# Vector negates and splits the row maxima in place of GpSimd, in a fused attention and quantized feed-forward layer on 8 cores, with seven pairs of weight buffers from the output projection on and four raw value buffers

## The chip, the cores and the metric

The kernel runs on all 8 cores of one Trainium2 chip, every core with its own share of the tokens and no traffic between cores. The metric is the device time in microseconds (us) of the slowest core. Engines are named as in the profile: PE is TensorE (PEld its weight loads), DVE is Vector, ACT is Scalar, POOL is GpSimd, and SP is the engine whose queue issues the DMAs.

## The reference, cut to what matters

```python
x = L0_attn_x                                  # (4, 512, 1024) f32, 32 heads of 32
h = layernorm(x)
q, k, v = h @ Wq.T + bq, h @ Wk.T + bk, h @ Wv.T + bv        # per head, causal softmax
x = x + softmax(mask(q @ k.T / sqrt(32))) @ v @ Wo.T + bo
h = layernorm(x)
e = norm(h, axis=-1)
w_l = dequant_kbit(qweight, lut4, 4)           # (1024, 1024), 4-bit codes through a table per row
w_h = dequant_kbit(qweight, lut8, 8)
x = x + where(e > 64, h @ w_h.T, h @ w_l.T) + bias
```

The 8-bit branch is skipped at run time where no token needs it, as here.

## The kernel before, in words

**Tiling.** A core takes one batch and two of its four token tiles of 128 as its own (queries, output, feed-forward) and computes keys and values for all four. Products have f32 accuracy by splitting: each operand is a rounded part (`hi`) and a rest (`lo`), and a product is three matmuls (hi·hi, hi·lo, lo·hi). ACT makes `hi` (`split_hi`, L623 and L628), DVE or POOL makes `lo` (`split_lo`, L377).

**Weights** come in chunks of 128x1024. Chunks 0 and 1 are Q and K of head group 0, 2 to 9 are the value projection, 10 to 23 are Q and K of groups 1 to 7, 24 to 31 the output projection (`WO_CHUNK` = 24), and 32 to 39 the feed-forward (`F_CHUNK` = 32; these are slices of the dequantized matrix `ffn_w` in SBUF). A chunk is loaded by SP into one of two raw buffers (`w_raw`, L405), then split into one of three pairs (`w_hi`, `w_lo`, `RING` = 3). `split_hi(n)` waits on `w_used` until PE is through with chunk n - 3. The raw chunks 29 to 31 have buffers of their own in `late`.

**Stages.** LayerNorm and transposes of x; Q and K of group 0; values in all eight PSUM banks, which ACT then empties (L685); Q of group 1 and the scores of head 0; K of group 1. After that come 37 slots (`SLOTS`), numbered 0 to 36, one head a slot up to 31. Slot s holds on PE: scores of head s + 1 (L1111 to L1114), the transpose of the maxima of head s (L1155), half of 12 projection matmuls, every second slot the product with the values (L1142), the turned scores of head s (L1125 to L1128), the other half of the matmuls, and transposes of dequantized weights (L1170), finished heads (L1160) and groups (L1165). Projections end in slot 22.

**One head's chain.** DVE takes the row maxima (L801, L802; `maximum(s)`). POOL negates them and splits the result into two columns of `max_cols` (`negative(s)`, L541 and L543). PE turns the columns, ACT copies them into two rows of the operand `stack` (L696), PE computes the turned scores with the maximum already subtracted, ACT takes the exponential (L726). `maximum(s + 1)` stands at the start of slot s in DVE's program, and `negative(s + 1)` in slot s on POOL behind that slot's table leaves.

**Dequantization.** Eight tiles, 12 DVE operations each (`dequantize`: masks L829, lowest bit L838, selects L816), fed by eight linear leaves a tile from ACT (L649) and POOL (L528). DVE does `DQ_BEFORE` = 34 of the 96 before slot 0 and 7 in four slots after that. Leaves and splits are placed by tables: `leaves_of_chunk`, `leaves_of_slot`, `chunk_of_slot` (an even slot s splits chunk 14 + s/2, up to chunk 26, on ACT ahead of that slot's exponential).

**SP's queue** is in order. In slot 23 it issues, behind the 12 transfers of `stack(7)`, the transfers of `load_late`: two tiles of x, two broadcast rows (`bo`, `fbias`) and raw chunks 29 to 31.

**Output projection.** A step (kt, t) is six matmuls with 512 columns (L1229) for weight chunk 24 + kt and own tile t. Three steps (0..2, 1) stand in slots 26, 28 and 30, three (0..2, 0) in slots 32 to 34, and ten behind the slots; the last weight transposes stand behind (7, 0). Then per tile: residual sum and statistics on DVE, six short POOL operations for the reciprocal root (L518 to L523), `x1_normalize` on DVE (L780), transposes, `hi` on ACT (L746), `lo` on DVE (L982), and 16 feed-forward steps. POOL adds the bias into the kept rows (L610).

## Time and profile before

| | us |
|---|---|
| median of 3 runs (lowest, highest) | 324.35 (322.66, 324.83) |
| the profiled execution: its own time | 322.99 |
| its span, slowest core | 321.1 |
| spans of the 8 cores | 316.5 to 321.1 |

The time of an execution is 1.9 us more than the span of its slowest core. Busy time is the union of an engine's instructions. In the timeline a row may hold several instructions of one form (x6); the brackets at its end give the idle time before it and who ended it. Core 0 is shown unless a row's group says otherwise.

### The profile page before, as it was taken

To read this page: it belongs to the slowest core of one execution; us is meant where nothing else is said; L and a number is where in the kernel's file an instruction comes from. 1 tells how busy PE (TensorE), PEld (TensorE's weight loads), DVE (VectorE), ACT (ScalarE), POOL (GpSimd) and SP (SyncE) were. 2 spreads that over 40 slices of the span, in tenths; PEclk is the share of its full clock that TensorE was granted. 3 is DMA by queue.
4 is the path that set the end of the run, shared out by engine and by line. 5 is a ranking of instruction groups with operands and counts; after the bars stand their busy time and mean duration, and the time that the engine had idled before them with its cause. 6 is when DMAs were issued, how large, how long until landed. Compare 5 with 4: busy or idle time off the path is not lost.

```text
span 321.1 us, 4437 instructions; the slowest of 8 cores (316.5 to 321.1 us)
## 1 busy us (share of the span) xinstructions
PE 269.7 (84%) x1593; PEld 211.6 (66%) x1593; DVE 230.9 (72%) x301; ACT 165.0 (51%) x217; POOL 140.6 (44%) x167
## 2 busy tenths in 40 slices
...
GB/s 196 223 66 133 139 162 117 140 22 109 76 65 134 144 84 196 10 123 166 28 162 91 131 158 45 200 37 147 264 301 27 0 0 2 0 0 0 2 58 80
DMA packets 16386, 32.42 MB, mean 101 GB/s; under 512 B 7652, under 2 KB 7652, under 8 KB 16360
## 3 DMA queue, kind: packets, MB, share of 16 engines
...
q14 instruction: 11, 0.09, 0.1%
...
## 4 chain that ended last, share of the span: by engine, by line
PE 25%; DVE 13%; POOL 10%; issue 7%; ACT 7%; SPq 4%; DMA 3%; DVEq 0%; POOLq 0%; ACTq 0%
PE score_ps L1229 6%; SPq L421 4%; PE pv_ps L1142 4%; PE k_ps L1093 4%; POOL look L528 3%; POOL max_cols L541 3%; DMA w_raw<-w_chunks 3%; DVE w_lo L377 2%; POOL w_lo L377 2%; PE q_ps L1229 2%; DVE look L816 2%; PE q_ps L1093 2%; DVE row_max L802 2%; PE k_ps L1229 2%; POOL max_cols L543 1%
## 5 line engine op out<-in xcount | busy, mean ns | idle before, releaser
L528 POOL TENSOR_SCALAR look<-low_bit,lut_diff,lut 128x1024 f32<-128x1024 f32 x30 | 49.1, 1642 | 52.8 <-DVE look L816 28.8
L541 POOL TENSOR_SCALAR max_cols<-row_max 128x2 fp32r<-128x2 f32 x32 | 28.2, 880 | 62.6 <-DVE row_max L802 62.6
L816 DVE COPY_PREDICATED look<-masks,look 128x1024 int32<-128x1024 uint16 x32 | 45.0, 1406 | 12.8 <-POOL look L528 9.5
L623 ACT ACTIVATE w_hi<-w_raw 128x1024 fp32r<-128x1024 f32 x29 | 30.6, 1057 | 24.1 <-DMA w_raw<-w_chunks 20.0
L816 DVE COPY_PREDICATED ffn_w<-masks,look 128x1024 int32<-128x1024 uint16 x24 | 38.0, 1581 | 0.6
L726 ACT ACTIVATE probs<-st_ps 128x768 f32<-128x768 f32 x32 | 26.0, 811 | 11.6 <-PE st_ps L1128 11.3
L649 ACT ACTIVATE look<-low_bit,lut,lut_diff 128x1024 f32<-128x1024 f32 x22 | 27.2, 1238 | 8.3 <-DVE ffn_w L816 8.0
L1093 PE MATMUL k_ps<-xT_hi,w_hi 128*128 128x512 f32 (+1 forms) x72 | 28.4, 395 | 1.3 <-POOL w_lo L377 1.3
L829 DVE TENSOR_TENSOR masks<-words,places 128x1024 uint16<-128x1024 uint16 x32 | 28.4, 903 | 0.1
L1142 PE MATMUL pv_ps<-probs,values 128*33 128x256 f32 (+1 forms) x256 | 27.3, 362 | 1.1 <-ACT probs L726 1.1
L377 POOL TENSOR_TENSOR w_lo<-w_raw,w_hi 128x1024 fp32r<-128x1024 f32 x10 | 24.8, 2481 | 7.3 <-ACT w_hi L623 5.4
L377 DVE TENSOR_TENSOR w_lo<-w_raw,w_hi 128x1024 fp32r<-128x1024 f32 x19 | 23.7, 1246 | 5.8 <-ACT w_hi L623 5.8
L1093 PE MATMUL q_ps<-xT_hi,w_hi 128*128 128x256 f32 x64 | 21.9, 343 | 7.0 <-ACT values L685 4.5
L801 DVE TENSOR_REDUCE row_max<-score_ps 128x1 f32<-128x256 f32 x32 | 13.4, 419 | 19.5 <-PE score_ps L1114 19.5
L1093 PE MATMUL k_ps<-xT_hi,w_lo 128*128 128x512 f32 (+1 forms) x72 | 26.6, 370 | 0.0
L1093 PE MATMUL k_ps<-xT_lo,w_hi 128*128 128x512 f32 (+1 forms) x72 | 26.6, 369 | 0.0
L696 ACT ACTIVATE stack<-tr_ps 4x256 fp32r<-4x256 f32 x32 | 12.1, 377 | 25.8 <-PE tr_ps L1155 25.6
L1142 PEld LDWEIGHTS pv_ps<-probs,values 128*33 128x33 f32 x256 | 14.7, 121 | 12.4 <-issue 4.6
L1155 PE MATMUL tr_ps<-identr,max_cols 128*100 128x128 f32 x64 | 12.5, 279 | 12.0 <-POOL max_cols L543 4.1
L802 DVE TENSOR_REDUCE row_max<-score_ps 128x1 f32<-128x512 f32 x32 | 21.8, 682 | 0.0
L1125 PE MATMUL st_ps<-stack 100*128 100x128 f32 (+1 forms) x128 | 21.5, 292 | 0.0
L1093 PE MATMUL q_ps<-xT_lo,w_hi 128*128 128x256 f32 x64 | 20.0, 312 | 0.0
...
## 6 DMA issues: line engine op xcount, KB each, us to landing
w_raw<-w_chunks SPq DMA_DIRECT2D x29, 512.0 KB, 4.0
...
ffn_w<-x SPq DMA_DIRECT2D x4, 512.0 KB, 4.6
late<-w_chunks SPq DMA_DIRECT2D x3, 512.0 KB, 12.3
late<-x SPq DMA_DIRECT2D x2, 512.0 KB, 4.2
...
late<-bo SPq DMA_DIRECT2D x1, 512.0 KB, 5.7
```

Source lines behind the costliest of these rows:

```text
L377: eng.tensor_tensor(lo, raw, hi, ALU.subtract).then_inc(w_lo_done[by_vector(n)], 1)
L528: pool.tensor_scalar(look_buffer(o, LEAF_TO[j]).bitcast(F32), low_bit[:, :], lut_diff[:, o, j:j + 1], lut[:, o, 2 * j:2 * j + 1], ALU.mult ...
L541: pool.tensor_scalar(hi, row_max[par][:, :], -1.0, None, ALU.mult).then_inc(neg_max_hi, 1)
L623: act.activation(w_hi[n % RING][:, :], raw_chunk(n), ACT.Copy).then_inc(w_hi_done, 1)
L649: act.activation(look_buffer(o, LEAF_TO[j]).bitcast(F32), low_bit[:, :], ACT.Identity, bias=lut[:, o, 2 * j:2 * j + 1], scale=lut_diff[:, ...
L726: act.activation(probs[s % PROBS][:, :], st_ps[:, 0:6 * P], ACT.Exp, scale=SCALE)\
L802: dve.tensor_reduce(row_max[par][:, 1:2], score_ps[:, 512:1024], AXIS.X, ALU.max).then_inc(max_done, 1)
L816: dve.copy_predicated(dst, masks[plane][:, :], src).then_inc(dq_done, 1)
L829: dve.tensor_tensor(masks[plane][:, :].rearrange("p (s h) -> p s h", s=SPAN), halves.unsqueeze(1).to_broadcast([P, SPAN, D // SPAN]), plac ...
L1093: return pe.matmul(proj_bank(n % 2)[:, t0:t1], w[:, kt * P:(kt + 1) * P], xt[:, kt, t0:t1], start=start, stop=(i == STEPS - 1 and t1 == (Q ...
L1142: mm = pe.matmul(pv_ps[rows, q0:QN], values[:, tile, 2 * pair + place, :], probs[(2 * pair + place) % PROBS][:, at:at + QN - q0], start=(i ...
L1229: mm = pe.matmul(banks[OUT_BANKS[2 * t + half]], a[:, kt, tokens], w[:, half * 512:(half + 1) * 512], start=(kt == 0 and part == 0), stop= ...
```

## The change

- **Maxima.** `negative(s)` is gone from POOL. Its two operations (negate 128x2, and the rest of the split) stand in `maximum(s)` on DVE, directly behind the two reductions, each waiting for the one before.
- **Pairs.** From chunk 24 on there are seven pairs (`PAIRS_LATE`): the three old ones, one over `qk_parts`, two over `xT_hi`, one over a stack. `split_hi` of chunks 27 to 30 waits until those are free; later chunks wait for chunk n - 7.
- **Raw buffers.** Value chunks have four raw buffers (`V_RAWS`) over the attention output, and leave `w_raw` to chunks 10 and 11, which are loaded ahead. Chunks 29 to 31 use `w_raw` like the others; chunks 27 to 30 are loaded and split in slots 24 to 30 (`chunk_of_slot` up to 31), and `load_late` loses its three chunks. `late` moves over `xT_lo` and the turned x1 over the stacks.
- **Stack rows.** The constant rows of `stack` come by two POOL DMAs at the start, and two copies of 4x3072 (L673) go from ACT.
- **Dequantization.** 30 operations before slot 0 and 8 in four slots; the leaves that stood behind `split_hi(8)` and `split_hi(10)` stand behind 9 and 11, and ACT's share of the last ones between the fourth and fifth of the eight value copies.
- **Output projection.** Tile 0 goes first, in the banks of `q_ps` and `k_ps`: (0..4, 0) in slots 23, 25, 27, 29, 31; (0, 1) in 32; (5, 0), (1, 1) in 33; (2, 1), (6, 0) in 35; behind the slots (3, 1), (7, 0), the last weight transposes and (4..7, 1).
- **Feed-forward.** Seven chunks are split ahead, tile 0's steps come first and tile 1's transposes stand behind the fifth of them; the split of chunk 30 goes to DVE and that of 28 to POOL; POOL adds the bias after tile 1's `lo`.

```diff
+V_RAWS = 4
...
-RAW_LAST = F_CHUNK - 3
+PAIRS_LATE = RING + 4
...
-DQ_BEFORE = DQ_FIRST * DQ_OPS - 2
+DQ_BEFORE = DQ_FIRST * DQ_OPS - 6
...
-DQ_FOUR_SLOTS = 7
+DQ_FOUR_SLOTS = 8
...
     n = SLOT_CHUNK + s // 2
-    return n if s % 2 == 0 and n < WO_CHUNK + RING else None
+    return n if s % 2 == 0 and n < F_CHUNK else None
...
-    first = {3: (0, 0, 4), 5: (0, 4, 8), 7: (1, 0, 4), 8: (1, 4, 8), 10: (2, 0, 4)}
+    first = {3: (0, 0, 4), 5: (0, 4, 8), 7: (1, 0, 4), 9: (1, 4, 8), 11: (2, 0, 4)}
...
-    return V_CHUNK <= n < SLOT_CHUNK - 2 or n >= WO_CHUNK + RING or n > V_CHUNK and n % 2 == 1
+    return V_CHUNK <= n < SLOT_CHUNK - 2 or n >= WO_CHUNK + RING + 2 or n > V_CHUNK and n % 2 == 1
...
-                for n in range(RAW_LAST, F_CHUNK):
-                    sp.dma_start(raw_chunk(n), w_chunks[n]).then_inc(w_last_loaded[n - RAW_LAST], 16)
...
-                if s % 2 == 0 and n < WO_CHUNK + RING:
+                if s % 2 == 0:
                     load_w(n)
...
+            for i in range(2):
+                pool.dma_start(stack_of[i][ROW_MASK:ROWS, :, :],
+                               rows.unsqueeze(1).to_broadcast([ROWS - ROW_MASK, GH, QN + SEQ])).then_inc(rows_set, 16)
...
-                if s + 1 < HEADS:
-                    negative(s + 1)
...
+            pool.wait_ge(x_lo_done, 2 * (TILES + OWN))
             for t in range(OWN):
...
+                if n >= WO_CHUNK + PAIRS_LATE:
+                    act.wait_ge(w_used, n - PAIRS_LATE + 1)
+                elif n == WO_CHUNK + RING:
+
+                    for pair in range(2):
+                        act.wait_ge(stacked[pair], GROUPS * 6 * 16)
+                elif n in (WO_CHUNK + RING + 1, WO_CHUNK + RING + 2):
+
+                    act.wait_ge(w_used, WO_CHUNK)
+                elif n == WO_CHUNK + RING + 3:
+
+                    act.wait_ge(st_done, (GROUPS - 1) * GH)
...
             for b in EVACUATE:
+                if b == EVACUATE[TILES]:
+
+                    for o, j in leaves_of_chunk(QK_CHUNK + 3):
+                        if leaf_engine(o, j) == BY_SCALAR:
+                            leaf(o, j)
...
                 dve.wait_ge(scores_done, s + 1)
-                if s >= 2:
-
-                    dve.wait_ge(neg_max_done, s - 1)
                 dve.tensor_reduce(row_max[par][:, 0:1], score_ps[:, 0:QN], AXIS.X, ALU.max)
                 dve.tensor_reduce(row_max[par][:, 1:2], score_ps[:, 512:1024], AXIS.X, ALU.max).then_inc(max_done, 1)
...
+                if s >= 2:
+
+                    dve.wait_ge(tr_fill, turned("max", s - 2))
+                hi = max_cols[par][:, :, ROW_MAX]
+                dve.wait_ge(max_done, s + 1)
+                dve.tensor_scalar(hi, row_max[par][:, :], -1.0, None, ALU.mult).then_inc(neg_max_hi, 1)
+                dve.wait_ge(neg_max_hi, s + 1)
+                dve.tensor_tensor(max_cols[par][:, :, ROW_MAX + 1], row_max[par][:, :], hi.bitcast(F32), ALU.add)\
+                    .then_inc(neg_max_done, 1)
...
-            early = {HEADS - 2 * (RING - kt): (kt, OWN - 1) for kt in range(RING)}
-            early.update({HEADS + kt: (kt, 0) for kt in range(RING)})
+            early = {HEADS - 9: [(0, 0)], HEADS - 7: [(1, 0)], HEADS - 5: [(2, 0)], HEADS - 3: [(3, 0)],
+                     HEADS - 1: [(4, 0)], HEADS: [(0, 1)], HEADS + 1: [(5, 0), (1, 1)],
+                     HEADS + 3: [(2, 1), (6, 0)], HEADS + 4: [(3, 1)]}
```

On ACT, at the end of the value projection, this stands in the program before (L623 splits a chunk, L649 is a leaf, L685 empties a value bank):

```order
24 L623 ACTIVATE w_hi<-w_raw 128x1024 x2
25 L649 ACTIVATE ffn_w<-low_bit,lut,lut_diff 128x1024
26 L649 ACTIVATE look<-low_bit,lut,lut_diff 128x1024
27 L623 ACTIVATE w_hi<-w_raw 128x1024
28 L685 ACTIVATE values<-q_ps 128x16x32
29 L685 ACTIVATE values<-k_ps 128x16x32
```

And now (L635, L661 and L696 are those lines in the changed kernel):

```order
22 L635 ACTIVATE w_hi<-w_raw 128x1024 x2
23 L696 ACTIVATE values<-q_ps 128x16x32
24 L696 ACTIVATE values<-k_ps 128x16x32
25 L696 ACTIVATE values<-score_ps 128x16x32 x2
26 L661 ACTIVATE ffn_w<-low_bit,lut,lut_diff 128x1024
27 L661 ACTIVATE look<-low_bit,lut,lut_diff 128x1024
```

The two leaves and the split of chunk 11 no longer stand between the end of the value projection and the first two value copies: the split is ahead of the place where the leaves were, and the leaves are behind four copies.

On SP, around `load_late` in slot 23 (`stack` x12 is group 7's, `late` the late loads), before:

```order
35 L405 DMA w_raw<-w_chunks 128x1024 x2
36 L421 DMA stack<-qk_parts 32x768 x12
37 L429 DMA late<-x 128x1024 x2
38 L430 DMA late<-bo 128x1024
39 L431 DMA late<-fbias 128x1024
40 L433 DMA late<-w_chunks 128x1024 x3
41 L405 DMA w_raw<-w_chunks 128x1024 x2
```

And now:

```order
36 L425 DMA w_raw<-w_chunks 128x1024 x2
37 L441 DMA stack<-qk_parts 32x768 x12
38 L449 DMA late<-x 128x1024 x2
39 L450 DMA late<-bo 128x1024
40 L451 DMA late<-fbias 128x1024
41 L425 DMA w_raw<-w_chunks 128x1024 x5
```

The five loads of the last row are chunks 27 to 31, issued in slots 24 to 30 and behind the slots; before, the last row's two were chunks 27 and 28, which ACT split in slots 32 and 33.

On PE, behind the transposes of the last pair of heads (slot 33), before (`score_ps` is tile 0 of the output here):

```order
938 L1160 MATMUL tr_ps<-ident,pair_out 128x128 x2
939 L1229 MATMUL score_ps<-w_hi,attT_hi 128x512
940 L1229 MATMUL score_ps<-w_lo,attT_hi 128x512
941 L1229 MATMUL score_ps<-w_hi,attT_lo 128x512
942 L1229 MATMUL score_ps<-w_hi,attT_hi 128x512
943 L1229 MATMUL score_ps<-w_lo,attT_hi 128x512
944 L1229 MATMUL score_ps<-w_hi,attT_lo 128x512
```

And now (`q_ps` and `k_ps` are tile 0, `score_ps` tile 1, `xT_hi` a pair of weights laid over x):

```order
946 L1176 MATMUL tr_ps<-ident,pair_out 128x128 x2
947 L1245 MATMUL q_ps<-xT_hi,attT_hi 128x512 x2
948 L1245 MATMUL q_ps<-xT_hi,attT_lo 128x512
949 L1245 MATMUL k_ps<-xT_hi,attT_hi 128x512 x2
950 L1245 MATMUL k_ps<-xT_hi,attT_lo 128x512
951 L1245 MATMUL score_ps<-w_hi,attT_hi 128x512
952 L1245 MATMUL score_ps<-w_lo,attT_hi 128x512
```

Before, this is step (1, 0), with tile 0's steps from (2, 0) to (7, 0) to come; now it is step (5, 0), followed by (1, 1), and tile 0 needs only (6, 0) and (7, 0) more.

## Rows read from the trace of the kernel before

**Rows 1.** The page, busy time by engine.

```profile
PE 269.7 (84%) x1593; PEld 211.6 (66%) x1593; DVE 230.9 (72%) x301; ACT 165.0 (51%) x217; POOL 140.6 (44%) x167
```

**Rows 2.** Stretches of core 0: length, busy PE, PEld, DVE, ACT, POOL, clock, DMA.

```profile
77.70:95.70 18.00, 13.13 (x65) 11.59 (x66) 14.97 (x16) 11.01 (x15) 6.70 (x4) 0.81 0.33 92
95.70:224.00 128.30, 116.17 (x863) 91.60 (x862) 98.56 (x145) 81.79 (x119) 68.96 (x73) 1.00 0.42 111
224.00:245.70 21.70, 17.30 (x107) 12.20 (x105) 16.95 (x24) 9.29 (x14) 12.93 (x14) 0.76 0.82 234
245.70:277.70 32.00, 26.62 (x135) 18.99 (x133) 20.71 (x24) 15.00 (x19) 9.56 (x7) 0.89 0.02 8
277.70:288.70 11.00, 6.43 (x35) 4.79 (x33) 9.04 (x15) 5.46 (x7) 3.39 (x9) 1.00 0.00 0
288.70:315.00 26.30, 25.61 (x104) 19.65 (x105) 14.58 (x17) 8.46 (x11) 6.98 (x5) 0.94 0.06 21
```

**Rows 3.** Timeline, PE and ACT at the end of the value projection.

```profile
82.16 0.55 PE L1093 MATMUL q_ps<-xT_hi,w_hi 128*128 128x256 f32 x1 [4.51 <-ACT values L685]
...
78.22 1.24 ACT L649 ACTIVATE ffn_w<-low_bit,lut,lut_diff 128x1024 f32<-128x1024 f32 x1 [6.80 <-DVE low_bit L838]
...
81.44 0.57 ACT L685 ACTIVATE values<-q_ps 128x512 f32<-128x512 f32 x1
```

**Rows 4.** Groups by line in 95.7 to 224 us (slots 0 to 25).

```profile
L541 POOL TENSOR_SCALAR max_cols<-row_max 128x2 fp32r<-128x2 f32 x27 | 24.5, 906 | 56.4 <-DVE row_max L802 56.4
L816 DVE COPY_PREDICATED look<-masks,look 128x1024 int32<-128x1024 uint16 x14 | 18.8, 1342 | 6.5 <-POOL look L528 4.9 <-ACT look L649 1.1 <-issue 0.2
L829 DVE TENSOR_TENSOR masks<-words,places 128x1024 uint16<-128x1024 uint16 x16 | 15.3, 962 | 0.1
L801 DVE TENSOR_REDUCE row_max<-score_ps 128x1 f32<-128x256 f32 x26 | 10.9, 420 | 16.8 <-PE score_ps L1114 16.8
```

**Rows 5.** Timeline, DVE and POOL in one slot with a projection.

```profile
184.25 0.68 DVE L829 TENSOR_TENSOR masks<-words,places 128x1024 uint16<-128x1024 uint16 x1
185.58 0.18 DVE L933 RECIPROCAL inv_sum<-tr_ps 128x4 f32<-128x4 f32 x1 [0.64 <-PE tr_ps L1160]
185.79 0.29 DVE L938 TENSOR_TENSOR att<-tr_ps,inv_sum 128x128 f32<-128x128 f32 x1
186.00 2.19 DVE L829 TENSOR_TENSOR masks<-words,places 128x1024 uint16<-128x1024 uint16 x1
...
185.24 2.40 POOL L377 TENSOR_TENSOR w_lo<-w_raw,w_hi 128x1024 fp32r<-128x1024 f32 x1
```

**Rows 6.** SP's queue at the late loads, and their time to landing; the last row is core 1.

```profile
226.67 1.07 SPq L429 DMA_DIRECT2D late<-x  x2
228.73 1.76 SPq L433 DMA_DIRECT2D late<-w_chunks  x3
...
late<-w_chunks SPq DMA_DIRECT2D x3, 512.0 KB, 13.8
late<-fbias SPq DMA_DIRECT2D x1, 512.0 KB, 12.0
...
late<-fbias SPq DMA_DIRECT2D x1, 512.0 KB, 8.6
```

**Rows 7.** Timeline, ACT in slot 26 and PE in slot 27.

```profile
225.67 0.38 ACT L696 ACTIVATE stack<-tr_ps 4x256 fp32r<-4x256 f32 x1 [0.51 <-PE tr_ps L1155]
...
233.44 0.66 PE L1125 MATMUL st_ps<-stack 100*128 100x256 f32 x4
```

**Rows 8.** Timeline, PE's waits around the last slots, and tile 1's normalization.

```profile
252.47 0.44 PE L1160 MATMUL tr_ps<-ident,pair_out 128*128 128x128 f32 x2 [1.13 <-ACT stack L696]
...
254.57 2.59 PE L1142 MATMUL pv_ps<-probs,values 128*33 128x256 f32 x16 [1.13 <-ACT probs L726]
...
271.41 0.48 PE L1229 MATMUL score_ps<-w_hi,attT_hi 128*128 128x512 f32 x1 [1.91 <-DVE w_lo L377]
...
290.39 3.22 DVE L780 TENSOR_SCALAR look<-late,ln_mv,ln_rs 128x1024 f32<-128x1024 f32 x1 [0.63 <-POOL ln_rs L523]
```

More of the change, by code:

```diff
@@ L53, with raw_home, raw_uses @@
 CHUNKS = F_CHUNK + KT
-RAW_LAST = F_CHUNK - 3
+PAIRS_LATE = RING + 4
+def raw_home(n):
+    return RAW_RING + (n - V_CHUNK) % V_RAWS if V_CHUNK <= n < V_CHUNK + KT else n % RAW_RING
+def raw_uses(n):
+    return sum(raw_home(i) == raw_home(n) for i in range(n))
 STEPS = 3 * KT
@@ L214, in build @@
         att = [sb(f"att{i}", [P, OWN, P]) for i in range(2)]
+        att_base = (nc.sbuf_base + 31) // 32 * 32
         attT_hi = sb("attT_hi", [P, GROUPS, QN], F32R)
+        early = nc.alloc_sbuf_tensor_at("early", [P, V_RAWS, D], F32, offset=att_base)
         attT_lo = sb("attT_lo", [P, GROUPS, QN], F32R)
+        raws = [w[:, :] for w in w_raw] + [early[:, i] for i in range(V_RAWS)]
         ffn_w = sb("ffn_w", [P, OTILES, KT, P])
@@ L479, in _ @@
                     load_late()
-            for n in range(WO_CHUNK + RING, RAW_LAST):
-                load_w(n)
+            load_w(F_CHUNK - 1)
             for t in range(OWN):
@@ L734, in _ @@
                     split_hi(n)
-            for n in range(WO_CHUNK + 2 * RING, F_CHUNK):
-                split_hi(n)
             for s in (SLOTS, SLOTS + 1):
@@ L747, in _ @@
                                    bank.rearrange("p (k t) -> p k t", k=4), ACT.Copy).then_inc(x_hi_done, 1)
+            for n in range(F_CHUNK, F_CHUNK + 5):
+                split_hi(n)
+            x1_hi(0)
+            for n in range(F_CHUNK + 5, F_CHUNK + 7):
+                split_hi(n)
+            x1_hi(1)
             for t in range(OWN):
```

171 lines of the change are left out of this document (76 added, 95 removed).

## The prediction

> **What bounds the kernel now.** I read the busy shares first, then the stretches, then who ended PE's and DVE's idle time in each. PE is busy 84% of the span, DVE 72%, POOL 44% [rows 1], so PE is the first suspect, but the stretches are not alike [rows 2]. Slots 0 to 25 take 128.3 us, 4.93 a slot; PE is busy 116.2 of it (4.47 a slot), DVE 98.6 (3.79 a slot). Two engines that are both nearly full and wait for each other in every slot bound this stage, PE ahead. In slots 26 to 29 (21.7 us) PE has 4.4 us idle, its mean clock is 0.76, and the DMA engines are 0.82 busy: the late loads fall there. From there to the end of output step (7, 0) at 277.7 us PE is idle 5.4 of 32.0 us, partly because DVE still dequantizes and splits late [rows 8]. Then comes a chain of LayerNorm, 11.0 us, with 26.3 us of feed-forward, in which PE is nearly full. The end of the value projection is a place of its own: PE waits 4.51 us for ACT, and in 77.7 to 95.7 us its clock is 0.81 [rows 2, 3].
>
> **The change, part by part.** The sum is made against the profiled execution, 322.99 us, which lies 0.4% under the median of 324.35 us and inside the three runs.
>
> *End of the value projection: -5.4.* PE's last value product ends at 77.65 us (82.16 - 4.51). ACT starts two leaves at 78.22 us, which had waited for DVE, then a split, and only at 81.44 us the first value copy [rows 3]. Now split and leaves are out of the way and the copy starts as PE ends: 81.44 - 77.7 = 3.7 us less, of which PE keeps a wait of 0.8. PE's work then runs without the long idle ahead of it: in 77.7 to 95.7 us it was busy 13.1 us at a mean clock of 0.81 [rows 2], which at 1.00 would be 2.4 us less. That would be 3.7 + 2.4 = 6.1; but chunk 12 is still split by ACT behind all copies and by POOL (2.40 us, [rows 5]), and I take 0.7 off for it. DVE is not late for the first maximum, as four dequantization steps are no longer ahead of it. Bounds: 3.7 (clock stays low) to 6.1. Cleaner raw loads for the values give nothing: PE waits under 0.5 us in that stage.
>
> *Slots 0 to 25: 0.* On DVE, the two small operations form a chain behind the reductions. The nearest rows are the reciprocal and the product that waits for it, 0.21 us from start to start [rows 5]. Two of these, and 0.03 for the first wait, are 0.45 us a head, 11.7 us in 26 slots. Dequantization gets 52 steps there instead of 45; a step costs 1.23 us on average (the selects near 1.5, the masks 0.96, [rows 4]), so 8.6 us. DVE then has 98.6 + 11.7 + 8.6 = 118.9 of 128.3 us, PE still 116.2. What is gained: POOL's 0.91 us negation with its second half [rows 4] leaves the chain, POOL's queue no longer stands 56 us in wait for maxima, and its leaves come earlier, for which DVE waited 4.9 us. I put these against the rest: two engines at 91 and 93% must wait for each other more than before, and I take 0. Bounds: -7 (PE's pace of 4.66) to +14 (below).
>
> *The load of chunk 27: +11.* SP issues the late loads in slot 26 at 226.67 us, because the 12 stack transfers stand ahead [rows 6]. Now chunk 27 is issued right behind them, where the first late chunk was, at 228.7. `fbias` landed 12.0 us after its issue at 228.25, at 240.3; the three chunks behind it had a median of 13.8 us. So chunk 27 lands near 241.7. ACT wants it in slot 26, after the stack copy of 225.67 [rows 7]: it stands some 15 us, and behind it in its queue are that slot's pair copy, exponential and the next stack copy. PE and DVE go on into slot 27 and stop at its turned scores (233.44) and heads. These come after 241.7 + 1.06 (split) + 0.4 + 0.8 + 1.2 (leaf) + 0.4, that is 245.5, 12 us later; I take 11. In core 1 `fbias` landed in 8.6 us, which would make it 8. Bounds: 0 (it lands in time) to 13. The three chunks that were loaded in this burst are no longer behind it, but what is behind does not delay what is ahead.
>
> *Slots 26 to 29, without that stall: -1.7.* DVE has 17.0 us; with four pairs of small operations (1.8) and a step more (1.2) it has 20.0, and it sets the pace: 21.7 - 20.0. Bounds: -3.5 to +2.
>
> *Slot 30 to (7, 0): -8.5.* Before, 11 output steps stand from slot 30 to (7, 0), now 8; a step is six matmuls, and in the feed-forward 104 took 25.6 us at a clock of 0.94 [rows 2], 0.23 each at 1.00 and 1.4 a step, so 4.2 us of PE's 26.6 are moved behind (7, 0), where PE waited for the LayerNorm. 22.4 remain, with the waits for ACT's copy and exponential, 1.13 each [rows 8]: 24.7. DVE has its last dequantization step in slot 32 instead of behind the last slots, and waits like the 1.91 us for a late `lo` go. The clock of 0.89 should rise with fewer gaps, for which I take 1.2 off: 23.5, against 32.0. Bounds: -11 to -5.
>
> *LayerNorm and feed-forward: -1.5.* The chain from (7, 0) has the same links: statistics, six operations on POOL, normalization, transposes, `hi`, `lo`. Tile 1's statistics no longer stand ahead of tile 0's `lo`, but two splits do; I get 10.0 instead of 11.0. Then 16 steps are 22.4, transposes 1.1, a wait of 1.0 for chunk 39, which gets its pair only when (0, 1) is done, and 1.3 for a lower clock after the idle: 25.8 instead of 26.3. The bias on POOL, which held tile 1's normalization to 3.22 us [rows 8], moves behind; the early steps of tile 0 hide that anyway. Bounds: -4 to +2.
>
> Sum: -5.4 + 0 + 11 - 1.7 - 8.5 - 1.5 = -6.1, so 316.9, and I forecast 317 us. The copies of stack rows (2.8 us each) go from ACT where ACT had waited for loads: nothing.
>
> **The rule that speaks against it.** In [rows 5] a mask operation of 0.68 us takes 2.19 us; it started at 186.00, while POOL's split of 2.40 us ran from 185.24, and ended half a microsecond after it. So DVE operations can stand while POOL works. The Trainium skill (SBUF — State Buffer, "SBUF: two separate sides") has a rule for it: Vector and GpSimd have one pair of ports in common, held for a whole instruction, and a Vector operation with two SBUF inputs wants it when GpSimd reads SBUF. By that rule the trace agrees for the masks, and the added subtraction, which reads `row_max` and `hi`, would stand too. Before, POOL bore such waits off DVE's queue.
>
> **Rivals.**
> - *DVE becomes the bound (slower).* Place: the new pair in `maximum(s)`. POOL waits through DVE's selects and gets its turn in the reductions, just ahead of the pair. If each head waits for the rest of a leaf (1.2) or split (2.4), say 1.1 us, DVE needs 4.57 + 1.1 = 5.67 us a slot where there were 4.93: +0.74 in 30 slots, 22 us over my sum, 339. From a mean wait of 0.75 us on (over 327.6), it decides. For it: the 2.19 us row. Against it: without `max_cols` POOL works under 40% of the slots.
> - *It gives and takes (no change).* A wait of 0.3 to 0.5 us a head: DVE at 4.9 to 5.1 us a slot, +6 over my sum, 323.
> - *Chunk 27 is in time.* Its load overtakes the broadcasts, or the slots before are so much longer that ACT comes later. Then 11 us go: 306. For it: in core 1 the landing was quicker by 3.4 us; against it: SP's order.
> - *The shorter chain pays in every slot.* PE sets the pace with 4.66 us: -7, 310. For it: DVE's idle time before the maxima was 16.8 us, ended by PE's scores [rows 4]; so DVE was early.
>
> **How the numbers follow.** Chances: forecast 0.42 (own range 313 to 321), chunk 27 in time 0.19, PE's pace 0.12, no change 0.18, DVE the bound 0.09. The range 304 to 325 leaves out most of the last and the case that both good rivals hold. A measurement of this kernel tells about 1% from no change, so 321.1 and 327.6 us are the limits. Faster: 0.40 + 0.19 + 0.12 + 0.04 of the fourth, 0.75; within 1%: 0.16; slower: 0.09.
>
> **What would show it.** Right: the first value copy at once after the last value product, and the scores of head 1 near 90 us; DVE busy over 90% of slots 0 to 25 at some 4.9 us a slot; ACT idle for 11 us or more ahead of the split of chunk 27, ended by its load, with PE and DVE idle together; no select behind the slots; (7, 0) some 23.5 us after slot 30 begins. Wrong: no such idle time on ACT, a DVE pair that takes much over 0.45 us, or slots over 5.2 us.

## The result and the profile after

The changed kernel takes 344.52 us (median of 4 runs, 341.24 to 345.74) where the kernel before, on the same chip, takes 323.5 us: a ratio of 1.0606, with a 95% interval of 1.0549 to 1.0664. It is 6% slower. The forecast of 317 us had the sign wrong, and the range of 304 to 325 does not hold the time.

The profiled execution has a span of 343.9 us on its slowest core, core 6 (the others 333.7 to 342.9). All rows of the changed kernel below are of core 6, and those of each run of its slowest core. The busy times of core 6, from the page, answer to [rows 1]:

```profile
PE 272.0 (79%) x1593; PEld 214.4 (62%) x1593; DVE 247.9 (72%) x364; ACT 159.2 (46%) x215; POOL 110.4 (32%) x106
```

No engine is fuller than before. PE has about as much work (272.0 us for 269.7) in a longer span; DVE has 17 us more and the same share. So the engines wait more, and the stretches say where. They answer to [rows 2] and have the same columns (length, busy PE, PEld, DVE, ACT, POOL, clock, DMA); here are the end of the value projection up to the scores of head 1, slots 0 to 25, slots 26 to 29, slot 30 to the end of step (7, 0), and the rest:

```profile
77.70:89.90 12.20, 11.42 (x68) 9.54 (x67) 7.78 (x12) 9.98 (x14) 7.17 (x3) 1.00 0.34 103
89.90:243.20 153.30, 129.45 (x876) 101.15 (x875) 123.09 (x206) 85.86 (x122) 41.05 (x22) 0.92 0.40 103
243.20:279.30 36.10, 18.58 (x107) 14.15 (x106) 22.74 (x34) 11.49 (x17) 11.41 (x6) 0.69 0.41 105
279.30:300.00 20.70, 18.85 (x109) 13.80 (x108) 14.21 (x19) 9.40 (x13) 3.47 (x2) 0.92 0.08 26
300.00:343.90 43.90, 32.40 (x147) 24.73 (x145) 24.87 (x32) 13.24 (x18) 12.01 (x14) 0.96 0.07 26
```

Against [rows 2], slots 0 to 25 are 25.0 us longer (153.3 for 128.3), slots 26 to 29 14.4 us (36.1 for 21.7), slot 30 to (7, 0) is 11.3 us shorter (20.7 for 32.0), and the scores of head 1 begin 5.8 us earlier (89.9 for 95.7). The rest is 43.9 us, where it was 321.1 - 277.7 = 43.4. The sum, -5.8 + 25.0 + 14.4 - 11.3 + 0.5, is the 22.8 us by which the span grew.

In slots 0 to 25 DVE is busy 80% and PE 84%; before, it was 77% and 91%. So DVE isn't full: both wait, PE 23.9 us where it was 12.1, and PE's mean clock is 0.92 where it was 1.00. The groups of that stretch (busy us, mean ns, then idle time just before and who ended it) show DVE's load and PE's new wait:

```profile
L836 DVE COPY_PREDICATED look<-masks,look 128x1024 int32<-128x1024 uint16 x18 | 24.0, 1334 | 3.1 <-POOL look L545 3.0
L397 DVE TENSOR_TENSOR w_lo<-w_raw,w_hi 128x1024 fp32r<-128x1024 f32 x7 | 12.8, 1834 | 0.0
L810 DVE TENSOR_REDUCE row_max<-score_ps 128x1 f32<-128x256 f32 x26 | 10.9, 419 | 20.4 <-PE score_ps L1130 20.4
L821 DVE TENSOR_TENSOR max_cols<-row_max,max_cols 128x2 fp32r<-128x2 f32 x26 | 8.6, 329 | 0.9
L819 DVE TENSOR_SCALAR max_cols<-row_max 128x2 fp32r<-128x2 f32 x26 | 8.4, 322 | 2.7
...
L1127 PE MATMUL score_ps<-stack 98*128 98x256 f32 x26 | 8.7, 335 | 7.7 <-DVE row_max L811 7.7
```

The pair (L819, L821) has a mean of 0.65 us a head, but its median is 0.33: most pairs cost nearly nothing. Three of the 26 hold an operation of over 2 us and one an operation of 1.23 us. An operation that takes much longer than the same one elsewhere is said to stand, and its extra time is called a stand. This is one of them, DVE first and then POOL:

```profile
114.95 0.57 DVE L819 TENSOR_SCALAR max_cols<-row_max 128x2 fp32r<-128x2 f32 x1
115.56 2.31 DVE L821 TENSOR_TENSOR max_cols<-row_max,max_cols 128x2 fp32r<-128x2 f32 x1
...
115.47 2.38 POOL L397 TENSOR_TENSOR w_lo<-w_raw,w_hi 128x1024 fp32r<-128x1024 f32 x1
```

A sum of 128x2 that takes 0.16 us elsewhere ends when POOL's split ends, both at 117.9 us. The splits meet one another too. This is slot 8, which takes 8.3 us where it took 5.5, with the wait that followed on PE:

```profile
134.62 3.38 DVE L397 TENSOR_TENSOR w_lo<-w_raw,w_hi 128x1024 fp32r<-128x1024 f32 x1
137.93 0.74 DVE L803 SCALAR_TENSOR_TENSOR qk_parts<-k_ps,bias,qk_parts 128x512 fp32r<-128x512 f32 x1
138.59 0.41 DVE L810 TENSOR_REDUCE row_max<-score_ps 128x1 f32<-128x256 f32 x1
138.92 0.67 DVE L811 TENSOR_REDUCE row_max<-score_ps 128x1 f32<-128x512 f32 x1
...
134.41 2.52 POOL L397 TENSOR_TENSOR w_lo<-w_raw,w_hi 128x1024 fp32r<-128x1024 f32 x1 [1.11 <-ACT w_hi L635]
...
139.74 0.55 PE L1127 MATMUL score_ps<-stack 98*128 98x256 f32 x1 [3.06 <-DVE row_max L811]
140.09 0.63 PE L1128 MATMUL score_ps<-stack 98*128 98x512 f32 x1
```

DVE's split, 1.22 us where it meets none of POOL's, takes 3.38; the maximum behind it is late, and PE waits 3.06 us for the score bank. The same comes once more in slot 20 (a split of 3.40 us, a wait of 3.04). Behind the wait the clock is at the lower level (granted clock 0.50 from 139.7 to 142.0 us): the matmul of 512 columns takes 0.63 us, 0.40 at the full clock. The slot that lost most is slot 23, with 9.0 us for 4.1; it holds the first early output step, of which more below. POOL did not start its split here in the kernel before; its queue stood at the negation of the next maximum, 56.4 us in all [rows 4], and let the split go only behind it.

### The profile page after: what moved, and what is told of

The parts are those of the page before. It is cut to its first block, busy times and chain, and to the rows that moved or that the text cites. A ratio compares the mean times of both kernels' runs of the same rounds, so it can differ in the third digit from the quotient of the medians.

```text
span 343.9 us, 4407 instructions; the slowest of 8 cores (333.7 to 343.9 us)
## 1 busy us (share of the span) xinstructions
PE 272.0 (79%) x1593; PEld 214.4 (62%) x1593; DVE 247.9 (72%) x364; ACT 159.2 (46%) x215; POOL 110.4 (32%) x106
## 4 chain that ended last, share of the span: by engine, by line
PE 44%; DVE 29%; DMA 7%; ACT 6%; POOL 5%; issue 4%; SPq 3%; DVEq 0%; ACTq 0%; POOLq 0%
PE k_ps L1109 10%; DVE look L836 5%; PE score_ps L1245 4%; DMA w_raw<-w_chunks 4%; DVE w_lo L397 4%; PE score_ps L1206 3%; PE st_ps L1206 3%; PE pv_ps L1158 3%; DVE ffn_w L836 3%; DMA ffn_w<-x 3%; DVE row_max L811 2%; SPq L441 2%; PE q_ps L1245 2%; PE st_ps L1141 2%; DVE max_cols L819 2%
## 5 line engine op out<-in xcount | busy, mean ns | idle before, releaser
L545 POOL TENSOR_SCALAR look<-low_bit,lut_diff,lut 128x1024 f32<-128x1024 f32 x30 | 54.2, 1812 | 167.2 <-DVE look L836 86.7
L836 DVE COPY_PREDICATED look<-masks,look 128x1024 int32<-128x1024 uint16 x32 | 42.8, 1339 | 10.9 <-POOL look L545 10.7
L836 DVE COPY_PREDICATED ffn_w<-masks,look 128x1024 int32<-128x1024 uint16 x24 | 33.6, 1399 | 0.6
L737 ACT ACTIVATE probs<-st_ps 128x768 f32<-128x768 f32 x32 | 25.9, 810 | 17.3 <-PE st_ps L1144 17.0
L810 DVE TENSOR_REDUCE row_max<-score_ps 128x1 f32<-128x256 f32 x32 | 13.4, 419 | 25.9 <-PE score_ps L1130 25.9
L1109 PE MATMUL k_ps<-xT_hi,w_hi 128*128 128x512 f32 (+1 forms) x72 | 30.5, 423 | 1.3 <-POOL w_lo L397 1.3
L661 ACT ACTIVATE look<-low_bit,lut,lut_diff 128x1024 f32<-128x1024 f32 x22 | 27.3, 1239 | 8.2 <-DVE ffn_w L836 8.0
L635 ACT ACTIVATE w_hi<-w_raw 128x1024 fp32r<-128x1024 f32 x20 | 21.2, 1058 | 21.2 <-DMA w_raw<-w_chunks 17.3
L707 ACT ACTIVATE stack<-tr_ps 4x256 fp32r<-4x256 f32 x32 | 12.1, 377 | 38.6 <-PE tr_ps L1171 38.4
L397 POOL TENSOR_TENSOR w_lo<-w_raw,w_hi 128x1024 fp32r<-128x1024 f32 x10 | 25.1, 2513 | 11.3 <-ACT w_hi L635 9.4
L1109 PE MATMUL k_ps<-xT_lo,w_hi 128*128 128x512 f32 (+1 forms) x72 | 28.2, 392 | 0.0
L1109 PE MATMUL k_ps<-xT_hi,w_lo 128*128 128x512 f32 (+1 forms) x72 | 28.2, 391 | 0.0
L849 DVE TENSOR_TENSOR masks<-words,places 128x1024 uint16<-128x1024 uint16 x32 | 26.2, 834 | 0.1
L1158 PE MATMUL pv_ps<-probs,values 128*33 128x256 f32 (+1 forms) x256 | 25.9, 348 | 0.0
L1141 PE MATMUL st_ps<-stack 100*128 100x128 f32 (+1 forms) x128 | 22.8, 304 | 0.0
L1158 PEld LDWEIGHTS pv_ps<-probs,values 128*33 128x33 f32 x256 | 14.1, 117 | 11.6 <-issue 5.1
L1141 PEld LDWEIGHTS st_ps<-stack 100*128 100x128 f32 x128 | 19.0, 208 | 1.0 <-issue 1.0
L1109 PE MATMUL q_ps<-xT_hi,w_lo 128*128 128x256 f32 x64 | 18.9, 295 | 0.0
## 6 DMA issues: line engine op xcount, KB each, us to landing
late<-bo SPq DMA_DIRECT2D x1, 512.0 KB, 10.4
```

Of the source, the lines that this page charges most:

```text
L397: eng.tensor_tensor(lo, raw, hi, ALU.subtract).then_inc(w_lo_done[by_vector(n)], 1)
L545: pool.tensor_scalar(look_buffer(o, LEAF_TO[j]).bitcast(F32), low_bit[:, :], lut_diff[:, o, j:j + 1], lut[:, o, 2 * j:2 * j + 1], ALU.mult ...
L635: act.activation(w_hi[pair_home(n)], raw_chunk(n), ACT.Copy).then_inc(w_hi_done, 1)
L661: act.activation(look_buffer(o, LEAF_TO[j]).bitcast(F32), low_bit[:, :], ACT.Identity, bias=lut[:, o, 2 * j:2 * j + 1], scale=lut_diff[:, ...
L737: act.activation(probs[s % PROBS][:, :], st_ps[:, 0:6 * P], ACT.Exp, scale=SCALE)\
L836: dve.copy_predicated(dst, masks[plane][:, :], src).then_inc(dq_done, 1)
```

## The experiments

Each ratio is against the kernel before on the same chip. Medians of different groups are from different chips, on which the kernel before took 323.5 to 325.7 us. The stages are from the profiled execution of each, slowest core; they are cut at the first score matmul of heads 1, 27 and 31, in us. The last stage is slot 30 to the end of the span.

| kernel | scores of head 1 at | slots 0 to 25 | slots 26 to 29 | slot 30 to end | median | ratio (95%) |
|---|---|---|---|---|---|---|
| before | 95.7 | 128.4 | 21.6 | 75.4 | 323 to 326 | 1 |
| changed | 89.9 | 153.3 | 36.1 | 64.6 | 344.5 | 1.061 (1.055 to 1.066) |
| neg_on_pool | 90.2 | 142.7 | 28.0 | 68.8 | 331.8 | 1.022 (1.012 to 1.031) |
| neg_on_dve_alone | 95.5 | 142.4 | 20.8 | 79.5 | 340.8 | 1.051 (1.041 to 1.061) |
| pace_of_before | 95.9 | 146.6 | 27.1 | 74.5 | 345.6 | 1.064 (1.054 to 1.073) |
| late_after_28 | 90.1 | 154.6 | 22.7 | 65.0 | 334.5 | 1.034 (1.027 to 1.041) |
| neg_on_dve_gate | 96.0 | 131.1 | 21.6 | 76.0 | 327.6 | 1.005 (1.002 to 1.009) |
| pair_twice | 95.7 | 134.8 | 20.2 | 76.0 | 329.3 | 1.013 (1.005 to 1.021) |
| gate_late | 90.5 | 150.8 | 22.9 | 65.3 | 331.8 | 1.020 (1.011 to 1.028) |
| pool_late_pace7 | 95.8 | 140.1 | 17.0 | 76.6 | 330.4 | 1.015 (1.006 to 1.025) |
| pace8_alone | 93.6 | 138.1 | 22.1 | 71.7 | 326.7 | 1.006 (1.003 to 1.009) |
| pool_late | 91.1 | 143.0 | 25.9 | 66.3 | 327.3 | 1.008 (1.005 to 1.011) |
| pool_late_steps | 90.3 | 138.2 | 22.8 | 70.5 | 321.6 | 0.989 (0.982 to 0.996) |
| gate_late_steps | 90.8 | 143.9 | 23.6 | 67.4 | 326.7 | 1.008 (1.005 to 1.011) |
| neg_dve_pace8 | 94.0 | 149.2 | 25.4 | 70.0 | 339.8 | 1.049 (1.043 to 1.054) |
| gate_late_steps_p7 | 95.8 | 129.5 | 23.0 | 75.1 | 325.9 | 1.008 (1.004 to 1.012) |

The eight cores of one execution differ: slots 0 to 25 take 126.3 to 129.5 us before, 151.3 to 157.2 in the changed kernel, and the spread is 0.8 us (gate_late_steps_p7) to 7.6 us (pool_late_pace7, 132.5 to 140.1). The medians over the cores are 128.1 before, 154.0 changed, 141.2 neg_on_pool, 142.0 neg_on_dve_alone, 146.0 pace_of_before, 130.6 neg_on_dve_gate, 131.4 pair_twice, 135.3 pace8_alone, 140.4 pool_late and 135.9 pool_late_steps. So a difference of 10 us in this column is firm, and one of 3 us is not.

### First four: one part undone, or one part alone

**neg_on_pool** puts the negation back on GpSimd in the changed kernel.

```diff
-                hi = max_cols[par][:, :, ROW_MAX]
-                dve.wait_ge(max_done, s + 1)
-                dve.tensor_scalar(hi, row_max[par][:, :], -1.0, None, ALU.mult).then_inc(neg_max_hi, 1)
...
+                if s + 1 < HEADS:
+                    negative(s + 1)
```

> The changed kernel with one part undone: GpSimd negates and splits the maxima again, in the place where it did before; pace of dequantization, buffers, output steps stay as changed. Theory A (the pair on DVE, with what GpSimd does in the freed time, cost the 25 us in slots 0 to 25): slots 0 to 25 fall from 153 us to under 135 and the time from 344.5 to about 322. Theory B (8 dequantization steps in four slots and 30 ahead fill DVE too early; the pair is innocent): slots 0 to 25 stay over 145 us, time 338 to 346. The 10 us idle of ACT ahead of the split of chunk 27 stays under both, unless the slots get so much shorter that it grows to 12.

The time was 331.8 us, 12.7 less. Slots 0 to 25 fell to 142.7 us, by 10.6 of the 25.0. Theory A has the right part and less than half of the size; theory B's 145 us or more did not come either. Something else holds 14 us. ACT still waited 8.4 us for chunk 27 (6.6 to 10.4 over the cores), as expected.

**neg_on_dve_alone** makes only that one move in the kernel before (the same lines the other way).

> The kernel before with one part of the change alone: DVE negates and splits the maxima. Theory A: slower by 15 us or more (338 or above), slots 0 to 25 at 5.5 us or more instead of 4.93. Theory B: within 1% of the kernel before (320 to 327). A gain (the shorter chain) would give 316 or less.

It took 340.8 us, 5.1% more, with slots 0 to 25 at 142.4 us (5.48 a slot): moving two operations of 128x2 costs 14 us there. Theory A holds in this kernel. The trace shows how, across slots 12 and 13; first DVE, then POOL, then PE:

```profile
165.34 0.70 DVE L780 TENSOR_REDUCE row_max<-score_ps 128x1 f32<-128x512 f32 x1
166.15 1.73 DVE L788 TENSOR_SCALAR max_cols<-row_max 128x2 fp32r<-128x2 f32 x1
167.91 0.16 DVE L790 TENSOR_TENSOR max_cols<-row_max,max_cols 128x2 fp32r<-128x2 f32 x1
167.99 1.29 DVE L805 COPY_PREDICATED ffn_w<-masks,look 128x1024 int32<-128x1024 uint16 x1
169.18 0.47 DVE L934 SCALAR_TENSOR_TENSOR attT_lo<-tr_ps,bias,attT_hi 128x256 fp32r<-128x256 f32 x1
...
165.50 2.35 POOL L377 TENSOR_TENSOR w_lo<-w_raw,w_hi 128x1024 fp32r<-128x1024 f32 x1
...
169.70 0.39 PE L1144 MATMUL tr_ps<-identr,max_cols 128*100 128x128 f32 x2 [2.79 <-DVE attT_lo L934]
```

The reduction reads PSUM and runs its 0.70 us beside POOL's split. The negation reads and writes SBUF and stands until the split ends, at 167.9. Behind it in DVE's queue is `attT_lo`, which frees the one bank of `tr_ps`, and PE waits 2.79 us for that. Slot 13 takes 9.0 us, 5.4 before; slot 21 does the same. PE's waits for `attT_lo` grew from 3.8 us to 10.7 in this stage. Here too one of DVE's own splits meets one of POOL's, in slot 0, which takes 6.9 us for 4.2; PE waits for the maximum behind it:

```profile
98.02 3.37 DVE L377 TENSOR_TENSOR w_lo<-w_raw,w_hi 128x1024 fp32r<-128x1024 f32 x1
...
102.47 0.43 PE L1100 MATMUL score_ps<-stack 98*128 98x256 f32 x1 [3.61 <-DVE row_max L780]
```

**pace_of_before** sets the table of the changed kernel back.

```diff
-DQ_BEFORE = DQ_FIRST * DQ_OPS - 6
+DQ_BEFORE = DQ_FIRST * DQ_OPS - 2
-DQ_FOUR_SLOTS = 8
+DQ_FOUR_SLOTS = 7
```

> The changed kernel with one part undone: 34 dequantization steps before slot 0 and 7 in four slots, as before. Theory A: less than 5 us gained (339 to 345), as DVE still holds the pair. Theory B: slots 0 to 25 fall to under 135 us, time 322 to 328.

The time stayed, 345.6 us: nothing was gained, which is theory A and far from theory B's 322 to 328. But the stages did not stay. Slots 0 to 25 gained 6.7 us. Head 1's scores came at 95.9 us, so the whole gain ahead of the slots was gone, and the end took 74.5 us instead of 64.6. The pace moves time between stages.

**late_after_28** moves one call.

```diff
-                if s == slot_of_step(2 * GROUPS * STEPS - 1) + 1:
+                if s == 26:
                     load_late()
```

> The changed kernel with one place changed: the late loads (x, two broadcast rows) are issued after the loads of chunks 27 and 28, not ahead of both. If the 10.6 us idle of ACT ahead of the split of chunk 27 is only the queue behind those loads: 344.5 - 11 = about 333, and ACT's idle time there under 1 us. Rival: the time is lost elsewhere anyway (DVE's dequantization is late at that point, or the broadcasts then delay chunk 29 or the bias on GpSimd): 341 to 345.

The time was 334.5 us, 10 less. In the changed kernel SP issued the loads of x at 239.84 us and `fbias` at 241.43, then chunk 27 at 242.15, and ACT waited for its landing, 14 us later; in late_after_28 the same instruction has no wait, and slots 26 to 29 take 22.7 us. ACT's row in the changed kernel, and then in late_after_28:

```profile
256.22 1.06 ACT L635 ACTIVATE w_parts<-w_raw 128x1024 fp32r<-128x1024 f32 x1 [10.64 <-DMA w_raw<-w_chunks]
```

```profile
246.96 1.06 ACT L635 ACTIVATE w_parts<-w_raw 128x1024 fp32r<-128x1024 f32 x1
```

ACT waited 6.0 to 10.6 us for this load over the eight cores of the changed kernel, and in none of them in late_after_28. The rival falls.

### Next four: is it the work of the pair or what it stands behind

After these, theory A split in two. C: the stands cost the time. D: DVE's own added 0.37 us a head does.

**neg_on_dve_gate** is neg_on_dve_alone with one wait on GpSimd.

```diff
                 if n is not None and not by_vector(n):
+                    if s + 1 < HEADS:
+                        pool.wait_ge(neg_max_done, s + 2)
                     split_lo(pool, n)
```

> The kernel before with the pair on DVE, and one wait more on GpSimd: its split of a weight chunk starts only when DVE's pair of that slot is through, so where it started before. In the run without that wait, the 128x2 negation stood 1.73 us where it met the split (0.17 elsewhere), the lower part of attT behind it came late, and TensorE waited 2.8 us for it. Theory C (the stands cost the time, not the pair's own 0.37 us a head): slots 0 to 25 at 128 to 133 us instead of 142.4, time 323 to 328, and no pair over 0.6 us behind a split. Theory D (DVE's own added work, 0.37 us in each of 32 heads, lengthens every slot): 337 to 341 as without the wait.

It took 327.6 us, a ratio of 1.005, and slots 0 to 25 131.1 us: one wait on an idle engine takes back 11.3 of 14.0 us, as theory C said (one operation of a pair still took 0.98 us, behind a leaf). The stretch without the wait, and with it, in the columns of [rows 2]:

```profile
95.50:237.90 142.40, 121.98 (x865) 96.28 (x863) 109.24 (x197) 82.53 (x119) 36.81 (x21) 0.95 0.38 100
```

```profile
96.00:227.10 131.10, 117.82 (x865) 92.84 (x863) 108.82 (x197) 81.97 (x119) 40.68 (x21) 0.99 0.41 108
```

DVE is busy the same 109 us with the same 197 instructions. The stands did not go, they moved: now a mask or a select behind the pair stands (masks of 2.22 to 2.67 us, selects of 3.08 and 3.13), and no wait of PE's there is over 1.8 us, where three were 2.79 to 3.61. What DVE's operations take over the same ones elsewhere adds up to an estimated 10.5 us in neg_on_dve_alone and 10.7 with the wait. POOL stands too; its split starts behind DVE's select and takes 3.38 us instead of 2.35 (DVE's row, then POOL's):

```profile
166.40 1.33 DVE L807 COPY_PREDICATED look<-masks,look 128x1024 int32<-128x1024 uint16 x1
...
166.54 3.38 POOL L377 TENSOR_TENSOR w_lo<-w_raw,w_hi 128x1024 fp32r<-128x1024 f32 x1 [4.04 <-DVE max_cols L792]
```

In these rows, whichever begins first goes through, and the other waits for its end. That is the rule of the Trainium skill (SBUF — State Buffer, "SBUF: two separate sides"), which calls the shared ports "an exclusive lock, not a bandwidth split". By that rule the trace agrees, with 2.31 us behind 2.38 in one direction and 3.38 for 2.35 in the other, and the reductions of 0.42 and 0.70 us, which read PSUM, untouched.

**pair_twice** keeps GpSimd's negation and lets DVE do the pair as well, on a scratch tile.

```diff
+                dve.wait_ge(max_done, s + 1)
+                dve.tensor_scalar(extra_hi[:, :], row_max[par][:, :], -1.0, None, ALU.mult).then_inc(extra_done, 1)
+                dve.wait_ge(extra_done, 2 * s + 1)
+                dve.tensor_tensor(extra_lo[:, :], row_max[par][:, :], extra_hi[:, :].bitcast(F32), ALU.add)\
+                    .then_inc(extra_done, 1)
```

> The kernel before, with GpSimd's negation kept and in use, and DVE doing the same two small operations on a scratch tile as well, behind its reductions. It prices DVE's added work without any freed time on GpSimd. Theory C: 323 to 328, slots 0 to 25 under 133 us. Theory D: 335 or more, slots 0 to 25 over 139 us.

It took 329.3 us, 1.3% more, a little above theory C's 328, with slots 0 to 25 at 134.8 (133 expected) and far under theory D's 139. The work of the pair has a price, 4 us of the time and 6 of the stage (3 by the medians of the cores), under half of the 14.

**gate_late** is the changed kernel with late_after_28 and the same wait on GpSimd.

> The changed kernel with late loads behind chunk 28 (334.5 us when that stood alone) and the same wait on GpSimd ahead of its splits. Theory C: slots 0 to 25 fall from 154.6 us to about 142, as with the negation on GpSimd, and the time to about 323. Theory D: 332 to 336. If DVE's own splits, which took 3.4 us where they met GpSimd's, are what counts: 325 to 330, with these two gone.

This missed. The time was 331.8 us, 2.7 less than late_after_28, and slots 0 to 25 took 150.8 us, although no operation of a pair there took over 0.52 us and no DVE split over 1.3. Theory D's numbers came in the changed kernel, theory C's in the kernel before. But DVE still stood in this run, at other operations: the expectation of pace8_alone, below, says that it stood nowhere, which is true of the pair and the splits only. Selects took 2.23 to 3.50 us and a mask 2.86, and PE has two waits of 2.5 us for `qk_parts`:

```profile
99.62 3.50 DVE L838 COPY_PREDICATED look<-masks,look 128x1024 int32<-128x1024 uint16 x1
...
109.86 0.36 PE L1111 MATMUL q_ps<-xT_hi,w_hi 128*128 128x256 f32 x1 [2.48 <-DVE qk_parts L805]
```

So at the pace of 8 the wait on GpSimd is worth 3.8 us of slots 0 to 25, and taking the pair from DVE (pool_late, below) another 7.8; how much of the 7.8 is the pair's own work and how much the place of the stands that are left, no run parts.

**pool_late_pace7** combines the parts that had cost time: negation on GpSimd, late loads behind chunk 28, pace of before.

> The changed kernel with three parts changed: negation on GpSimd, late loads behind chunk 28, and the pace of before (34 steps ahead, 7 in four slots). If these are the three losses and they add: 331.8 - 10 for the loads, and slots 0 to 25 from 142.7 to about 131 (the two early output steps stay): 311 to 318, better than before. Rival (the early output steps and the later end of dequantization cost what the buffers give): 320 to 326.

It took 330.4 us, far over the 311 to 318 and over the rival's 320 to 326 as well. Slots 0 to 25 took 140.1 us, where 131 were expected; 8.2 of the 11.7 us over the kernel before lie in slots 23 to 25. The trace names a loss that I had not seen; PE in slot 23, with the first early output step (the last row is the next scores):

```profile
222.18 0.77 PE L1256 MATMUL q_ps<-w_hi,attT_hi 128*128 128x512 f32 x1 [2.50 <-issue]
222.74 0.63 PE L1256 MATMUL q_ps<-w_lo,attT_hi 128*128 128x512 f32 x1
223.17 0.63 PE L1256 MATMUL q_ps<-w_hi,attT_lo 128*128 128x512 f32 x1
...
225.39 0.36 PE L1138 MATMUL score_ps<-stack 98*128 98x256 f32 x1
```

Step (0, 0) writes the banks of `q_ps` and `k_ps`, which the last projection used in the slot before; DVE's last `qk_parts` ends at 222.1 us, and the step starts at 222.18. "Issue" hides a wait here: the one on `qk_lo_done`. In the changed kernel it is 3.66 us. The six matmuls then run at the lower clock (0.53 granted from 222.2 to 225.4 us).

### Third four: the pace and the output steps

**pace8_alone** changes only the two numbers of the table in the kernel before (30 ahead, 8 in four slots).

> The kernel before with one part of the change alone: 30 dequantization steps ahead of slot 0 and 8 in four slots. With the wait on GpSimd, DVE stood nowhere in the changed kernel and slots 0 to 25 still took 150.8 us, so something beside the stands is left there. Theory P (the pace): 52 steps in 26 slots instead of 45 lengthen slots 0 to 25 from 128.4 to 136 or more (a step is 1.2 us, seven are 8.6), of which the start of slot 0 gives 3 us back; time 326 to 332. Theory Q (the pace is hidden beside TensorE, the early output steps are what is left): 318 to 324.

Slots 0 to 25 took 138.1 us, 9.7 more, the stage before 2.1 less and the end 3.7 less; the time was 326.7 us. Theory P holds: seven more steps are 8.6 us, and little or none of it was hidden (9.7 us on the slowest core, 7.2 by the medians of the cores).

**pool_late** is pool_late_pace7 with the pace of 8.

> The changed kernel with the negation on GpSimd (331.8 alone) and the late loads behind chunk 28 (334.5 alone). If both gains add: 344.5 - 12.7 - 10 = about 322. With the pace of before besides it was 330.4, so under Theory P the pace costs in the slots what it gives at the end, and this comes to 320 to 325; if the pace of 8 is the larger loss, 331 or more.

It took 327.3 us, between the two expectations, 5 over the sum of the single gains: 17.2 us of the 22.7 that the two parts gave alone. So a part of each gain is the same time; one reason may be that DVE catches up while PE waits for the chunk, but no run shows it.

**pool_late_steps** moves the first four output steps a slot down.

```diff
-            early = {HEADS - 9: [(0, 0)], HEADS - 7: [(1, 0)], HEADS - 5: [(2, 0)], HEADS - 3: [(3, 0)],
+            early = {HEADS - 8: [(0, 0)], HEADS - 6: [(1, 0)], HEADS - 4: [(2, 0)], HEADS - 2: [(3, 0)],
```

> The same, with the first four output steps in slots 24, 26, 28 and 30 instead of 23, 25, 27 and 29. In slot 23 TensorE stood 2.5 to 3.7 us ahead of step (0, 0) in each run that had it there, as its banks are those of the last projections, and ran its six matmuls at the low clock behind that. Theory: the wait goes, 3 to 5 us less than the run pool_late (316 to 319). Rival: the time until (7, 0) does not change, as DVE sets it there: within 1.5 us of pool_late.

It took 321.6 us, 5.7 less than pool_late (3 to 5 expected; the 316 to 319 stood on a faster pool_late than the measured one), and the wait is gone. Its ratio to the kernel before is 0.989 (0.982 to 0.996, from four executions): this version is 1.1% faster than the kernel before. The rows answer to the last ones; the same matmuls start without a wait, behind the turned scores, and take 0.40 us instead of 0.63 (granted clock 1.00 from 224.9 to 226.9 us):

```profile
224.92 0.22 PE L1155 MATMUL st_ps<-mask_kq,identb 128*128 128x128 bf16 x1
224.95 0.48 PE L1256 MATMUL q_ps<-w_hi,attT_hi 128*128 128x512 f32 x1
225.27 0.40 PE L1256 MATMUL q_ps<-w_lo,attT_hi 128*128 128x512 f32 x1
225.50 0.39 PE L1256 MATMUL q_ps<-w_hi,attT_lo 128*128 128x512 f32 x1
```

**gate_late_steps** does the same with the pair on DVE and the wait on GpSimd.

> The pair on DVE, the wait on GpSimd ahead of its splits, late loads behind chunk 28, and the output steps as in the run above. Theory: 3 to 5 us under gate_late (327 to 329). Rival: 330 to 333.

It took 326.7 us, 5.1 less than gate_late, as expected or a little more.

### Last two: do the parts add

Left open was whether the three parts (14.0 us for the pair, 9.7 for the pace, 4.8 for the steps, the last from 143.0 less 138.2) add, and why the wait on GpSimd took back 11.3 us in the kernel before and 3.8 in the changed one.

**neg_dve_pace8** joins neg_on_dve_alone and pace8_alone.

> The kernel before with two parts of the change: the pair on DVE and the pace (30 steps ahead, 8 in four slots). If they add: slots 0 to 25 at 128.4 + 14.0 + 9.7 = 152 us, time 342 to 346. If they hide one another (the stands fall where TensorE waits for DVE already): slots 0 to 25 at 143 to 147, time 334 to 339.

Slots 0 to 25 took 149.2 us, the time was 339.8. That lies between the two expectations, nearer to the sum: 20.8 us of 23.7. With the 4.8 for the steps this comes to 154 us, where the changed kernel has 153.3. The match is for this order of adding them. Undone one at a time in the changed kernel, the pair gives back 10.6 us and the pace 6.7, less than the 14.0 and 9.7 that they cost alone, and with both undone 11.7 us are left (pool_late_pace7), not 4.8. So the three parts together account for the 25 us, but no part has one price of its own.

**gate_late_steps_p7** is gate_late_steps with the pace of before.

> The run gate_late_steps (slots 0 to 25 at 143.9 us) with the pace of before. If the pair's own 0.37 us a head costs only where DVE has the faster pace to keep: slots 0 to 25 at 131 to 135 us (131.1 in the kernel before with the pair and the wait, and the one output step of slot 24 on top). If the pair costs the same at either pace: 137 to 140. The start of slot 0 takes 5 us more and the end comes later as in pool_late_pace7, so the time says little: 324 to 332.

Slots 0 to 25 took 129.5 us, under the lowest expected, with the pair on DVE and one output step in them:

```profile
95.80:225.30 129.50, 119.30 (x870) 94.17 (x869) 107.67 (x196) 82.02 (x119) 40.62 (x21) 0.99 0.41 111
```

At the pace of 7 the pair costs nearly nothing once it stands behind no split; at 8, gate_late_steps has 14.4 us more. With the negation on GpSimd instead, the pace of 8 gives 138.2 (pool_late_steps), 5.7 us less than 143.9. So with the wait on GpSimd in place, the pair on DVE still has a price where DVE has the faster pace to keep.

## Why the prediction was wrong, by its own steps

- **End of the value projection, -5.4: right.** It came out at -5.8 at the scores of head 1. PE waits 0.78 us for ACT where it waited 4.51 [rows 3], and the clock in the stretch is 1.00 instead of 0.81. That the four steps fewer ahead of slot 0 matter was right too: with 34 instead of 30, the scores of head 1 come at 95.9 us and nothing is left of the gain (pace_of_before).
- **Slots 0 to 25, 0: this is the step that failed.** It measured +25.0 and lies outside its bounds of -7 to +14. DVE's load was near: 123.1 us busy, 118.9 forecast. What was wrong is the sentence that put the shorter chain and POOL's free queue against the added work and took 0. Three parts stand in its place. The pair: 14.0 us alone in the kernel before, 11.3 of which the wait on GpSimd takes back, so they come from where DVE and POOL meet. In the changed kernel the pair is worth 10.6 us (neg_on_pool), or 11.6 with the loads moved, of which the wait takes back only 3.8; most of it there is DVE's added work beside the faster pace, or stands that the wait did not remove. I had called POOL's 56 us of waiting for maxima [rows 4] a cost; it was what kept its splits behind the pair. The pace (9.7 us alone, 6.7 when undone in the changed kernel): I priced it at 8.6 us and hid it beside PE, and little or none of it was hidden. The early output steps (4.8 us when moved a slot down): I took their work out of the end, and left it out of the slots where it went, with the wait for the projection's banks.
- **DVE as the bound, the slower rival (339 us, 0.09): its mechanism was at work, in another form.** I had a wait of 1.1 us in each head, and a DVE that is full. It was 1 to 2.5 us in four heads of 26, besides two splits of DVE's own that took 2.2 us more than elsewhere, and DVE stayed at 80%. The pair's mean of 0.65 us is 0.32 over its median, far under the mean wait of 0.75 from which I let the rival decide; by my own rule it was the rival of no change, whose +6 us is also more than its 4.9 to 5.1 us a slot give in 30 slots (up to 5). A stand is paid by whoever waits for the next operation of the queue, not by its share of DVE's time. The row for it stood in [rows 5].
- **Load of chunk 27, +11: right.** ACT waited 10.64 us on the slowest core; without it, slots 26 to 29 are 13.4 us shorter and the time 10 us. The chunk landed 14 us after its issue, and I had 13. Because the slots ahead took longer, SP's issue came late as well, and the rival by which ACT would come later than the load did not hold.
- **Slots 26 to 29 without it, -1.7: missed by a little.** 22.7 us in late_after_28 against 21.7 is +1.0, within the bounds.
- **Slot 30 to (7, 0), -8.5: right mechanism, mis-sized.** It is -11.3, a little over the bound of -11: 20.7 us for 23.5. No dequantization was left in it behind slot 32, and PE is 91% busy.
- **LayerNorm and feed-forward, -1.5: +0.5, within the bounds.** The stretch from (7, 0) to the first feed-forward matmul took 10.6 us (10.0 forecast), the feed-forward 26.9 (25.8). PE waited 1.11 and 1.32 us for a `w_lo` of DVE there, the second of which I had.

- **The rule weighed against the change.** The subtraction stood behind POOL's splits (2.31 us), as the rule on the shared ports has it in the Trainium skill (SBUF — State Buffer, "SBUF: two separate sides"). The negation stood too (2.27 us), which I had not counted. That PE then waits 1.8 to 3.1 us came from what stands next in DVE's queue.

With the slots left out, the other terms sum to -6.1 as forecast and came to -2.2: the 25 us are the miss.

What stays open: how much of the loss in the slots is PE's wait and how much is the clock that falls behind it, since no run changed one without the other. In slots 0 to 25 of the changed kernel PE waits 11.8 us more and is busy 13.3 us more, of which the two early steps are about 5. Open too is how the pair's 7.8 us that remain at the pace of 8 with the wait on GpSimd (gate_late against pool_late) divide between its own work and the stands of other operations.
